# A four-layer conditional block: another order of the first group, a gate table in five wide operations, and the gate's exponential ahead of X 5

**Profiler page.** The page is one execution under the profiler, slowest core; times in us unless marked ns, Lnnn a source line. Parts: engine busy times, 40 slices in busy tenths (PEclk is TensorE's granted clock), DMA queues, the critical chain, the costliest instruction groups (busy, mean ns, idle before and its releaser), DMA issues.

```text
span 662.4 us, 12454 instructions
## 1 busy us (share of the span) xinstructions
PE 632.2 (95%) x4652; PEld 474.6 (72%) x4652; DVE 398.2 (60%) x834; ACT 335.9 (51%) x540; POOL 137.6 (21%) x199
## 2 busy tenths in 40 slices
PE   7779989999999999999999999999999999999996
PEld 5346576576787768777687767877687775979785
DVE  5887744874567637665466745676376664542425
ACT  3735465437535374544736375353745447354442
POOL 2211020037002330026002070023400260006000
PEclk8979999999999999999999999999999999999999
DMA  7045043013170313404062141703135040614200
GB/s 273 12 165 152 25 132 123 18 33 127 43 230 0 100 60 125 148 0 137 23 211 62 33 127 44 228 1 100 61 116 157 1 129 15 199 57 135 71 3 17
DMA packets 20147, 61.16 MB, mean 92 GB/s; under 512 B 3380, under 2 KB 3832, under 8 KB 20088
## 3 DMA queue, kind: packets, MB, share of 16 engines
q1 hardware_dynamic: 19224, 60.05, 28.4%
q10 hardware_dynamic: 864, 0.32, 0.2%
HBM read 58.26 MB, written 2.10 MB: 91 GB/s over the span
## 4 chain that ended last, share of the span: by engine, by line
PE 80%; DVE 10%; ACT 7%; issue 3%; DMA 1%; ACTq 0%; POOL 0%; DVEq 0%
PE banks L900 14%; PE banks L933 13%; PE banks L653 13%; PE banks L658 12%; PE banks L654 11%; PE banks L741 4%; PE banks L826 2%; PE banks L850 2%; PE banks L955 2%; ACT m_heads L1081 2%; DVE m_nat L1348 1%; DVE x L1459 1%; ACT h_hi L1135 1%; ACT probs L1076 1%; PE banks L730 1%
## 5 line engine op out<-in xcount | busy, mean ns | idle before, releaser
L1413 DVE SCALAR_TENSOR_TENSOR h_lo<-banks,h_hi 128x512 fp32r<-128x512 f32 x160 | 110.4, 690 | 132.1 <-ACT h_hi L1135 131.9
L1135 ACT ACTIVATE h_hi<-banks 128x512 fp32r<-128x512 f32 x160 | 95.7, 598 | 107.7 <-PE banks L658 103.7
L900 PEld LDWEIGHTS banks<-x,ring 128*128 128x128 f32 x768 | 94.6, 194 | 27.7 <-issue 11.6
L900 PE MATMUL banks<-x,ring 128*128 128x128 f32 x768 | 104.9, 282 | 7.1 <-DVE x L1459 5.5
L933 PE MATMUL banks<-h_ex,ring 128*128 128x128 f32 x768 | 103.6, 278 | 0.0
L933 PEld LDWEIGHTS banks<-h_ex,ring 128*128 128x128 f32 x768 | 94.5, 192 | 6.2 <-ACT h_ex L1132 2.1
L1348 DVE TENSOR_REDUCE m_nat<-banks 128x8 f32<-128x1024 f32 x64 | 76.6, 1218 | 27.1 <-PE banks L741 25.6
L1132 ACT ACTIVATE h_ex<-banks,wab_g 128x512 f32<-128x512 f32 x64 | 44.1, 689 | 76.2 <-PE banks L900 76.1
L1076 ACT ACTIVATE probs<-banks 128x1024 f32<-128x1024 f32 x64 | 63.7, 1027 | 26.5 <-PE banks L833 25.3
L653 PE MATMUL banks<-x_hi,sh_hi 128*128 128x512 f32 (+1 forms) x168 | 74.1, 441 | 0.0
L653 PE MATMUL banks<-h_hi,sh_hi 128*128 128x512 f32 x160 | 70.0, 438 | 0.4
(11 more groups left out here) (185 smaller groups left out, 915.3 us busy)
## 6 DMA issues: line engine op xcount, KB each, us to landing
ring<-experts SPq DMA_DIRECT2D x96, 512.0 KB, 4.0
x<-xT SPq DMA_DIRECT2D x8, 256.0 KB, 2.8
s<-sT SPq DMA_DIRECT2D x8, 256.0 KB, 3.9
out<-x SPq DMA_DIRECT2D x7, 256.0 KB, 2.0
ring<-shared SPq DMA_DIRECT2D x3, 512.0 KB, 6.3
outs<-shared SPq DMA_DIRECT2D x2, 512.0 KB, 8.2
wraw<-wqkvo SPq DMA_DIRECT2D x1, 256.0 KB, 5.0
const<-consts ACTq DMA_DIRECT2D x1, 256.0 KB, 4.4
```

What stands on the lines that cost most here:

```text
L900: last = nc.tensor.matmul(bank[:, cc * P:cc * P + P], ring[:, n % RING, cc * P:cc * P + P], src, start=True, stop=True)
L1135: nc.scalar.activation(dst, bank_h[u % 2], ACT.Relu).then_inc(act_unit, 1)
L1413: nc.vector.scalar_tensor_tensor(h_lo[:, u % 2], bank_h[u % 2], 0.0, h_hi[:, u % 2].bitcast(F32), ALU.max, ALU.subtract).then_inc(dve_lo, 1)
```

**Timings so far.**

| what | before |
|---|---|
| median of three runs | 665.44 us |
| the profiled execution | 664.25 us, span 662.4 us |
| TensorE (PE) busy | 632.2 us, 95% |
| VectorE (DVE) busy | 398.2 us, 60% |
| ScalarE (ACT) busy | 335.9 us, 51% |
| PE idle before L900 (first expert matmuls), put down to `x` of L1459 | 5.5 us |
| DVE in 25 to 45 us, by stretches of 5 us | 4.93, 4.90, 4.62, 4.89 us |
| PE in 40 to 45 us | 1.40 us, granted clock 0.66 |

**Task.**

```python
x = x + (einsum(einsum(x, A[lang]), B[lang]) + emb[lang])                  # layer 0
q, k, v = (s + b_self) @ Wq + bq, ...                                      # layer 1, 16 heads of 8
score = concat([q @ k_prev, sum(q * k_self)]); w = softmax(score)          # keys masked by length
x = x + (w[:-1] @ v_prev + w[-1] * v_self) @ Wo + bo
x = x + eo * w0 + s0 * w1 + s1 * w2                                        # layer 2: one expert, two shared
p = softmax(gate_vecs / 0.1)                                               # layer 3
wa, wb = p[type, type], p[type, type + 1]
expert_out = out_a * wa + out_b * wb
g = softmax(relu(concat([expert_out[:, 0], s0[:, 0], s1[:, 0], s2[:, 0]]) @ W1) @ W2)
x = x + expert_out * g0 + s0 * g1 + s1 * g2 + s2 * g3
```

**Modification.** The large constants get a semaphore of their own (`const_in`) and are issued ahead of the vectors on the same queue; `perm` becomes a step after `lora2`, and five warm matmuls are added. In the first group the projections come in the order keys, q, k_self, and k_self goes to another bank and is copied on ScalarE after `first_k`. The high and low parts of the shared weights move later, and X 0 goes ahead of the second `pair_exp`. The table is built with operations over both halves. `wab_g` is copied at `hid` instead of in `mix2`. In `STEADY`, `soft` stands ahead of `X 5`; on ScalarE it is the gate's exponential.

```diff
-START = [..., a("lora1"), *[a("warm", k) for k in range(3)],
-         a("stage"), a("natural"), a("lora2"), a("split_s"), a("masks"), a("low_w", 0), ...
-         a("M", 1), a("half", 5), *[a("warm_v", k) for k in range(6)], a("high_w", 0), a("high_w", 1),
-         a("M", 2), a("M", 3), a("pair_exp", 0), a("pair_t", 0), a("half", 7), a("M", 4), a("pair_max", 0), a("half", 6),
-         a("M", 5), *[a("pair_heads", jj) for jj in range(J)], a("E_first", 0), a("M", 7), a("M", 6),
-         a("pair_exp", 1), a("X", 0), a("weights"), a("split_w", 0), a("split_w", 1), a("E_first", 1), a("pair_t", 1),
-         a("pair_max", 1), a("self_sub"), a("X", 1), a("AV", 0), *[a("pair_heads", J + jj) for jj in range(J)],
+START = [..., a("lora1"), *[a("warm", k) for k in range(7)],
+         a("stage"), a("natural"), a("lora2"), a("warm"), a("perm"), a("split_s"), a("masks"), a("low_w", 0), ...
+         a("M", 1), a("half", 5), *[a("warm_v", k) for k in range(6)],
+         a("M", 2), a("M", 3), a("pair_exp", 0), a("pair_t", 0), a("high_w", 0), a("half", 7), a("M", 4), a("pair_max", 0),
+         a("half", 6), a("M", 5), *[a("pair_heads", jj) for jj in range(J)], a("high_w", 1), a("E_first", 0), a("M", 7), a("M", 6),
+         a("X", 0), a("pair_exp", 1), a("weights"), a("split_w", 0), a("E_first", 1), a("pair_t", 1),
+         a("pair_max", 1), a("self_sub"), a("X", 1), a("AV", 0), *[a("pair_heads", J + jj) for jj in range(J)], a("split_w", 1),
          a("weights_sum"), a("X", 2), ...
 SECOND
-     14: [a("S", 3), f("split3"), a("M", 6), f("split_w", 4)], 15.5: [a("mt")], 17: [a("E", 0), a("X", 0)]
+     14: [a("S", 3), f("split3"), a("M", 6)], 15.75: [a("mt")], 17: [a("E", 0), a("X", 0), f("split_w", 4)]
 STEADY
-     11: [a("E_keys", 2), f("hid", 0), a("E_max", 2), a("X", 4), f("logit", 0), a("X", 5), f("soft", 0), a("AV", 0), ...
+     11: [a("E_keys", 2), f("hid", 0), a("E_max", 2), a("X", 4), f("logit", 0), f("soft", 0), a("X", 5), a("AV", 0), ...
 PE proj
-                for bank, w in ((0, 1), (2, 0)):
+                for bank, w in ((0, 1), (2, 0)) if i else ((2, 0), (G, 1)):
 PE half
-                    pe.wait_ge(act_proj, 3)
+                    pe.wait_ge(act_proj, 2)
 ACT queue
+            nc.scalar.dma_start(const[:, 0:4 * P], consts[:, 0:4 * P]).then_inc(const_in, 16)
             nc.scalar.dma_start(vec[:], vecs).then_inc(vec_in, 16)
 ACT first_k
+                act.wait_ge(pe_proj, 3)
+                nc.scalar.activation(flat(k_self), bank_v, ACT.Identity, bias=bias[:, 2:3]).then_inc(act_proj, 1)
 ACT proj
+                if i == 0:
+                    act.wait_ge(pe_proj, 2)
+                    nc.scalar.activation(flat(q), bank_a[2][:], ACT.Identity, bias=bias[:, 0:1]).then_inc(act_proj, 1)
+                    return
 DVE natural
-                dve.wait_ge(tables_in, 16 * len(TABLES))
+            def perm_(i, _):
+                dve.wait_ge(const_in, 16)
                 natural(perm[:], ident).then_inc(setup_nat, 1)
 DVE weights_sum
-                for k in range(2):
-                    c(nc.vector.tensor_scalar(wab[:, k], labels_f[:], 0.0, gv[:, 0, k:k + 1], ALU.is_equal, ALU.mult))
-                    for t in range(1, TYPES):
-                        c(nc.vector.tensor_scalar(wab_t, labels_f[:], float(t), gv[:, t, t + k:t + k + 1],
-                                                  ALU.is_equal, ALU.mult))
-                        c.settle()
-                        c(nc.vector.tensor_tensor(wab[:, k], wab[:, k], wab_t, ALU.add))
+                for t in range(TYPES):
+                    c(nc.vector.scalar_tensor_tensor(wab_t if t else wab[:], labels_f[:].unsqueeze(1).broadcast_to([P, 2, NSEQ]), float(t),
+                                                     gv[:, t, t:t + 2].unsqueeze(2).broadcast_to([P, 2, NSEQ]),
+                                                     ALU.is_equal, ALU.mult))
+                    c.settle()
+                    if t:
+                        c(nc.vector.tensor_tensor(wab[:], wab[:], wab_t, ALU.add))
                         c.settle()
 DVE hid
+                if layer == 0 and not ahead(j):
+                    nc.vector.tensor_copy(wab_g[:], wab[:, :, bass.ds(j * NB, NB)]).then_inc(dve_wab, 1)
 DVE mix2
-                nc.vector.tensor_copy(wab_g[:], wab[:, :, bass.ds(j * NB, NB)]).then_inc(dve_wab, 1)
```

More of the change, by code:

```diff
@@ L115, in heads @@
     return [step(name, jj) for jj in range(J)]
[L118 to L121, removed]
-         a("M", 2), a("M", 3), a("pair_exp", 0), a("pair_t", 0), a("half", 7), a("M", 4), a("pair_max", 0), a("half", 6),
-         a("M", 5), *[a("pair_heads", jj) for jj in range(J)], a("E_first", 0), a("M", 7), a("M", 6),
-         a("pair_exp", 1), a("X", 0), a("weights"), a("split_w", 0), a("split_w", 1), a("E_first", 1), a("pair_t", 1),
-         a("pair_max", 1), a("self_sub"), a("X", 1), a("AV", 0), *[a("pair_heads", J + jj) for jj in range(J)],
+START = [a("load"), a("consts"), a("load_s"), *[a("warm", k) for k in range(7)], a("lora1"), *[a("warm", k) for k in range(7)],
+         a("stage"), a("natural"), a("lora2"), a("warm"), a("perm"), a("split_s"), a("masks"), a("low_w", 0), a("split_x"), a("ones"),
+         a("biases"), a("low_w", 1), a("pad"), a("proj"), a("first_k"), a("late_masks"), a("proj_v", 0), a("proj_v", 1), p("load"),
+         a("half", 0), a("half", 1), a("self"), *heads(a, "first_q"), a("half", 2), a("half", 3), a("M", 0), a("half", 4),
+         a("M", 1), a("half", 5), *[a("warm_v", k) for k in range(6)],
[3 more added lines that the diff above has]
+         a("pair_max", 1), a("self_sub"), a("X", 1), a("AV", 0), *[a("pair_heads", J + jj) for jj in range(J)], a("split_w", 1),
          a("weights_sum"), a("X", 2), a("X", 3), a("E_first", 2), a("self_w"), a("AV", 1), a("X", 4),
@@ L136 @@
      11: [f("hid", 0), a("proj_v", 0), f("logit", 0), a("S", 2), f("soft", 0), a("proj_v", 1), f("mix2"), a("M", 4)],
-     12.5: [a("M", 5)], 12.75: [f("high_w", 4)], 14: [a("S", 3), f("split3"), a("M", 6), f("split_w", 4)], 14.5: [a("M", 7)],
-     15: [a("mexp")], 15.5: [a("mt")], 16: [*heads(a, "m_heads"), a("self_sub")],
-     16.75: [a("self_w")], 17: [a("E", 0), a("X", 0)], 17.5: [a("X", 1)],
+     12.5: [a("M", 5)], 12.75: [f("high_w", 4)], 14: [a("S", 3), f("split3"), a("M", 6)], 14.5: [a("M", 7)],
+     15: [a("mexp")], 15.75: [a("mt")], 16: [*heads(a, "m_heads"), a("self_sub")],
+     16.75: [a("self_w")], 17: [a("E", 0), a("X", 0), f("split_w", 4)], 17.5: [a("X", 1)],
      18.5: [a("E", 1), a("X", 2)], 19: [a("AV", 0), a("X", 3)],
@@ L155 @@
      10.5: [a("E", 1), a("X", 2)], 10.75: [a("X", 3)],
-     11: [a("E_keys", 2), f("hid", 0), a("E_max", 2), a("X", 4), f("logit", 0), a("X", 5), f("soft", 0), a("AV", 0), a("AV", 1), f("mix2"),
+     11: [a("E_keys", 2), f("hid", 0), a("E_max", 2), a("X", 4), f("logit", 0), f("soft", 0), a("X", 5), a("AV", 0), a("AV", 1), f("mix2"),
           a("E", 3), a("X", 6)],
@@ L273, in cond_resid_kernel @@
         x2 = sb("x2", [P, NB, P])
-        wab_t = x2[:, 0, 0:NSEQ]
+        wab_t = x2[:, 0, 0:2 * NSEQ].rearrange("p (k n) -> p k n", k=2)
         x3 = sb("x3", [P, NB, P])
@@ L295, in cond_resid_kernel @@
         vec_in = sem("vec_in")
+        const_in = sem("const_in")
         tables_in = sem("tables_in")
@@ L387, in cond_resid_kernel @@
         EARLY = [(ints[:, 2], langs), (const[:, 4 * P:], consts[:, 4 * P:]), (ints[:, 0], lens)]
-        TABLES = [(const[:, 0:4 * P], consts[:, 0:4 * P]), (ints[:, 1], labels)]
+        TABLES = [(ints[:, 1], labels)]
         LATE_CONSTS = [(gv[:], gate_vecs), (g1_sb[:], g1), (g2_sb[:], g2r), (gw1_sb[:], gw1), (gw2_sb[:], gw2r)]
@@ L710, in proj @@
                     pe.wait_ge(pool_s2_lo, 1)
-                for bank, w in ((0, 1), (2, 0)):
-                    hi_passes(bank_a[bank][:], w_hi[:, w], w_lo[:, w], flat(s2_hi))
-                    lo_pass(bank_a[bank][:], w_hi[:, w], flat(s2_lo)).then_inc(pe_proj, 1)
+                for bank, w in ((0, 1), (2, 0)) if i else ((2, 0), (G, 1)):
+                    hi_passes(banks[:, bank], w_hi[:, w], w_lo[:, w], flat(s2_hi))
+                    lo_pass(banks[:, bank], w_hi[:, w], flat(s2_lo)).then_inc(pe_proj, 1)
             def proj_v(i, keys_too):
@@ L1250, in weights @@
                 dve.wait_ge(late_in, 16 * len(LATE_CONSTS))
+                dve.wait_ge(tables_in, 16 * len(TABLES))
                 c(nc.vector.tensor_copy(labels_f[:], ints[:, 1]))
@@ L1502, in mix_bank @@
                                                    ALU.mult, ALU.add).then_inc(done, 1)
-            run({"natural": natural_, "low_w": low_w, "masks": masks, "late_masks": late_masks, "pad": pad, "biases": biases, "lora1": lora1, "split_s": split_s, "lora2": lora2, "split_x": split_x, "proj": proj, "q_heads": q_heads_, "M": M, "mt": mt_, "pair_max": pair_max, "pair_heads": pair_heads,
```

(1 more changed line is left out.)

**Effect.** The kernel now needs 1.3% less time.

The changed kernel took 656.52 us (median of four runs, 655.98 to 657.02) against 665.44 us before. The ratio is 0.9866 with a 95% interval of 0.9849 to 0.9883: 8.9 us, between 7.8 and 10.0 us. Forecast were 659.4 us with a range from 656.8 to 662.2 us. The side was right, the gain was 1.5 times the forecast 6.0 us, and the time fell just out of the range.

The account below looks back on a forecast made before the run. TensorE was taken as busy 95% of the span, so only its waits could give time. First group 2.8 plus steady groups 3.6 made 6.4 us of 665.4 us, less 0.4 us for overlaps: 659.4 us, range 656.8 to 662.2 us.

Parts of the forecast that it names:

- Steady rounds: Six steady groups: exponential ahead of X 5 starts the mix about 1.05 us sooner; 0.56 us each, 3.4 us in all.
- took off 0.2 us in each round: Steady groups: X 5 comes 0.2 us later, so E 3 ends 0.2 us later; subtracted from 0.76 us.
- Second group: The group without an X 5: 0.2 us gained; the moved subtraction and later turned-maxima step had no term.
- First group: Up to 45 us, attention behind VectorE: first expert matmul 2.7 to 3.0 us sooner, 2.8 us in the sum.
- Scores about 1.0 us sooner: First group: sooner q and constants without `perm` bring first score matmuls and maxima about 1.0 us sooner, up to 1.6 us.
- `m_exp` freed from two copies: First group: `m_exp` no longer behind two sh_hi copies, so most of 1.08 us idling before `mt` goes: 0.9 us.
- Table in five operations: First group's gate table: ten narrow operations become five wide ones of about 0.25 us, 1.25 us together: 1.0 us saved.
- cost what it saved: First group, VectorE: one sh_lo subtraction only moves behind m_heads, so it brings no net saving.
- the 0.4 us taken off for overlaps: Whole kernel: 0.4 us subtracted from the summed gain of 6.4 us for overlaps.

**Why the side was right and the size was not.**

**What made the kernel faster.** The main cause is the order of two instructions on ScalarE: with the gate's exponential put ahead of one attention exponential in the six steady rounds, and nothing else changed, the kernel took 660.25 us against 665.02 us, 4.8 us (3.5 to 5.8 us) of the 8.9 us. The second group's edits alone gave 2.0 us (663.01 us), the first group's alone 1.1 us (663.91 us). The three add up to 7.9 us, within the interval of the whole, 7.8 to 10.0 us. The traces put the same three pieces at 5.08, 1.77 and 1.66 us, 8.5 us in all (the last is the start of the first `weighed`, 78.38 us on average of four traces with the old first group and 76.71 us of three with the new); against the 665.02 us of the runs beside the experiments, the change's 656.52 us is 8.5 us less too. Whether the rest is noise or the edits help each other stays open.

**Steady rounds: mechanism right, size too small (3.4 us forecast, 4.8 us measured).** The prediction saw that VectorE waits 1.39 us for the gate's exponential, which stands behind an attention exponential of 1.02 us (X 5), and that TensorE then waits 0.76 us for the mix. It took off 0.2 us in each round because X 5 would end later and with it the score matmuls E 3, the last ones ahead of layer 3's experts. That term is zero. E 3 starts 2.54 us behind the gate's first step on VectorE with the swap and 2.53 us without: ScalarE starts its next exponential 0.10 us behind the short one, so X 5 comes only 0.1 us later, and E 3 stands behind the value matmuls anyway (TensorE does not idle ahead of it). A round is 0.83 us shorter, six times. The 0.17 us copy of the table, which the prediction counted in, moves nothing there: 3.85 us from gate to experts with the exponential moved alone, 3.84 us with the whole change.

**Second group: left out (0.2 us forecast, 2.0 us measured).** The prediction took up only the copy of the table here, whose place is worth 0.07 us in the traces (TensorE's wait for the mix there is 0.68 us with the copy in the mix and 0.61 us without). The diff also moved a subtraction of 1.22 us on VectorE from between the last two maxima to behind them, and a TensorE step a quarter of a unit later. TensorE had idled 1.73 us there for the turned maxima, one of its longest single waits in the trace. With the subtraction alone moved the wait was 0.60 us and the kernel 1.6 us faster (663.89 us against 665.48 us); with both edits the wait was gone. This omission alone is larger than the 0.3 us by which the time fell out of the range.

**First group: too large (2.8 us forecast, 1.1 us measured).** Three of its terms, one by one:

- *Scores about 1.0 us sooner: not so.* The maxima start at 18.84 us with the change, 17.77 us with the first group's edits alone and 17.96 us with `perm` copied ahead of LoRA's addition; four executions with the old first group have 18.02, 18.22, 18.46 and 18.79 us. On average that is 0.2 us sooner. `perm` no longer waits for the labels, but the work behind it still waits for GpSimd: `perm` (0.97 us, not 0.27 us) or `hs` (0.89 and 0.92 us, not 0.22 us), copies on VectorE, last until GpSimd's subtraction is over. The old first group had this wait too: `hs` took 0.37, 0.51, 0.59 and 0.83 us there and ended 0.08 to 0.09 us behind GpSimd each time. Nor did the extra warm matmuls keep the projections at full clock. They ran at 0.63 us a matmul, the slow pace, from 13 to 16 us with the change and from 11.7 to 14.0 us with the first group's edits alone; before, from 11.3 to 14.1 us.
- *`m_exp` freed from two copies, 0.9 us: right.* From the first maxima to `mt` it is 5.67 us, 6.83 us before: 1.16 us.
- *Table in five operations, 1.0 us: right, and partly lost.* The table takes 1.30 us, not 2.31 us. But the prediction let the moved subtraction of the shared weights "cost what it saved". In the changed kernel it started 0.12 us behind a product of GpSimd and took 2.30 us, not 1.22 us; the kernel before had lost 0.67 us to the same product (`gv` 0.84 us, not 0.17 us). From `mt` to the finish only 0.38 us were won (12.39 us against 12.77 us).

The second group has the opposite case. The changed kernel, then the kernel before, where the subtraction is not there:

```profile
91.40 1.22 DVE L1190 TENSOR_TENSOR sh_lo<-outs,sh_hi 128x1024 fp32r<-128x1024 f32 x1
91.57 2.18 POOL L619 TENSOR_TENSOR kf<-s,mt 128x512 f32<-128x512 f32 x1 [6.69 <-DVE mt L1368]
```

```profile
92.93 1.27 POOL L617 TENSOR_TENSOR kf<-s,mt 128x512 f32<-128x512 f32 x1 [8.21 <-DVE mt L1355]
```

The Trainium skill, "SBUF — State Buffer", section "Who interferes with whom", says that VectorE and GpSimd share a pair of ports as an exclusive lock, that a 2-port copy of VectorE or one of its operations with two SBUF inputs contends for it, and that issue order decides who waits. Most rows here agree: `perm` took 0.27 us when it started 0.02 us ahead of GpSimd's subtraction and 0.97 us when it started 0.43 us behind it, and GpSimd's `kf` took 2.18 us when VectorE's subtraction had started 0.17 us ahead. One pair does not show it: with GpSimd's product started 0.11 us ahead of `sh_lo` the product took 2.46 us and `sh_lo` 1.21 us (the first group's edits alone), and with 0.12 us it was 1.34 and 2.30 us (the changed kernel). In each case one of the two took about 1.1 us longer; what chose between them is not shown.

**What a sooner start is worth.** The forecast put the first expert matmul 2.7 to 3.0 us sooner and handed all of it on to the end. It came at 42.69 to 44.18 us in three traces with the new first group and at 44.91 to 45.67 us in four with the old, 1.9 us sooner on average. Not all of that lasts. With the first group's edits alone it came 2.2 us sooner than in the trace before, and 1.2 us were left ten microseconds on. TensorE's idling while VectorE finishes the attention had dropped the granted clock to 0.50 (1.2 GHz) between 41 and 42 us in both traces, and it rose between 48 and 49 us in both, so more of the expert matmuls ran at half clock. By an estimate from the clock of each microsecond, half clock covered 3.1 us of the stretch from the first expert matmul to the second group's `keys` in the changed kernel, 3.5 us before and 5.9 us with the first group's edits alone; the stretch took 10.40, 10.60 and 11.65 us.

**The range.** It was 5.4 us wide and was set around a sum in which one group of edits had no term. The errors, +1.4, +1.8 and -1.7 us against the runs with one part each, partly cancelled, and the 0.4 us taken off for overlaps had nothing to answer to. That the time came within 0.3 us of the range is luck.

**What to carry to other kernels.**

On an in-order engine, look for a short instruction that another engine is waiting for behind a long one that nobody is yet waiting for: moving it ahead cost 0.1 us and paid 0.83 us a round. Give every moved line of a diff a term of its own, also in the stage that seems untouched, by looking at the longest single idle times of the bottleneck engine there. Before moving a wide VectorE copy or a two-input operation, see what GpSimd does at its new time, and count a head start in a stretch at half clock for less than its length (2.2 us were won there and 1.2 us were left).

**What the runs showed of the hardware that was not expected.**

- GpSimd can be the one that waits: its 128x512 product `kf` took 2.18 us when VectorE's 128x1024 subtraction had started 0.17 us ahead of it, and 1.27 us without. A VectorE operation of 12 columns took 0.84 us, not 0.17 us, behind a GpSimd product.
- The same first-group code runs differently from execution to execution. With the old first group, `keys` of the second group started at 55.51, 56.25, 56.37 and 56.95 us in four traces, 1.4 us apart: more than the first group's edits are worth (1.1 us timed), which is why two traces could not size them. Part of it is the clock: it rose at about 48.4, 49.6, 49.7 and 50.8 us. The Trainium skill, "TensorE: Matmul & The Clock Gate", section "What's actually happening", says that the point where the clock changes varies for one kernel, and these rows agree.
- In the changed kernel's trace the granted clock was 0.50 from 78 to 81 us after no longer idling than before the change (0.78 us ahead of the gate's matmuls in both), and eight value matmuls took 2.08 us, not 1.16 us. The trace before, and that of the variant with `perm` copied ahead of LoRA's addition, have 1.00 in the same stretch. It cost this trace about 0.6 us: from the first `weighed` to the first steady one it is 90.61 us, and 89.96 us in that variant. What made it fall is not shown. The rows of the changed kernel:

```profile
77.00:78.00 1.00, 1.00 (x9) 0.72 (x11) 0.33 (x2) 0.49 (x1) 0.00 (x0) 0.99 0.00 0
78.00:79.00 1.00, 1.00 (x8) 0.00 (x0) 0.62 (x5) 0.26 (x2) 0.00 (x0) 0.50 0.00 0
```
